# Moving a head's accumulator copy from ScalarE to VectorE in a fused attention and mixture kernel

## The diff under test

The copy of `AC` to `sums` for heads 0 to 14 is taken from ScalarE's stream and put into VectorE's, directly behind the reduction of the last maximum unit that TensorE issues in slot 2 of the next head. It waits for the same two semaphores and releases the same one. The number of units issued up to a slot is moved into a function, with the same value as before. The two partial takes of the last head stay on ScalarE.

```diff
+    def issued_by(slot):
+        return min(AHEAD - (-(slot * (NU_ALL - AHEAD)) // ((HALVES - 1) * SL - GAP)), NU_ALL)
...
-            def take_sums(h):
-                act.wait_ge(pv_done, (h + 1) * NT + PVC)
-                act.wait_ge(y_stored[h % 2], 64 * (h // 2 + 1))
-                s.activation(sums[h % 2][:, :], AC[:, :], ACT.Copy).then_inc(acc_free, 1)
...
                     if i == 3 and m == HALVES - 1:
                         take_half(0)
-                    elif i == 3 and m >= 2 and fresh(m):
-                        take_sums(m // 2 - 1)
...
+            def take_sums(h):
+                dve.wait_ge(pv_done, (h + 1) * NT + PVC)
+                dve.wait_ge(y_stored[h % 2], 64 * (h // 2 + 1))
+                v.tensor_copy(sums[h % 2][:, :], AC[:, :]).then_inc(acc_free, 1)
+            takes = {issued_by((2 * h + 2) * SL + VLAG) - 1: h for h in range(H - 1)}
...
                 for k in range(m * UNITS + 1, min((m + 1) * UNITS + 1, NU_ALL)):
                     max_unit(k)
+                    if k in takes:
+                        take_sums(takes[k])
...
-                    ratio = (m * SL + slot + 1) * (NU_ALL - AHEAD), (HALVES - 1) * SL - GAP
-                    due = range(issued, min(AHEAD - (-ratio[0] // ratio[1]), NU_ALL))
+                    due = range(issued, issued_by(m * SL + slot + 1))
```

## What the kernel has to compute

```python
xn  = layernorm(x, ln_g, ln_b)            # x: 1024 x 128
xfn = layernorm(xf, tln_g, tln_b)         # xf: 6404 x 96
q = (xn @ q_w + q_b).reshape(B, T, 16, 8)
k = (xfn @ k_w + k_b).reshape(B, N, 16, 8)
v = (xfn @ v_w + v_b).reshape(B, N, 16, 8)
att = einsum('bthd,bnhd->btnh', q, k) / sqrt(8)
w = softmax(att, axis=2)
y = einsum('btnh,bnhd->bthd', w, v).reshape(B, T, 128)
x = x + y
x = x + mixture_ffn(x)
```

## Where the time went without the edit

| | |
|---|---|
| time, median of 3 | 1120.23 us (1119.37 to 1121.29) |
| profiled execution, its own time | 1120.79 us |
| its span | 1118.9 us |
| granted TensorE clock, mean | 0.988 |
| PE busy | 1070.9 us (96%) |
| DVE (VectorE) busy | 1018.7 us (91%) |
| ACT (ScalarE) busy | 951.2 us (85%) |
| POOL (GpSimd) busy | 105.8 us (9%) |
| VectorE maximum units, L973 | x832, busy 927.7 us |
| ScalarE exponentials, L788 | x1600, busy 865.1 us |

### Its profile

How to read it: one execution, slowest core, us unless ns; L and a number is a source line. 1 busy time by engine, 2 the same in 40 slices (tenths; PEclk the granted TensorE clock), 3 DMA queues, 4 the chain that set the end, 5 groups by cost and what they waited for, 6 DMA issues and landing times.

```text
span 1118.9 us, 25575 instructions
## 1 busy us (share of the span) xinstructions
PE 1070.9 (96%) x10309; PEld 335.4 (30%) x10309; DVE 1018.7 (91%) x1131; ACT 951.2 (85%) x1768; POOL 105.8 (9%) x208
## 2 busy tenths in 40 slices
PE   3885999999999999999999999999999999999998
PEld 1541222222222222222222222222222222234466
DVE  7899999999999999999999999999999999934643
ACT  2760899999999999999999999999999999987521
POOL 6760000000000000000000000000000000000232
PEclk9996899999999999999999999999999999999999
DMA  5432014111111111111111111010202020010000
GB/s 159 142 123 67 9 43 95 37 38 34 39 35 39 35 39 34 39 35 39 34 40 35 40 30 44 25 49 18 56 18 56 18 56 5 8 41 1 1 1 19
DMA packets 50537, 46.94 MB, mean 42 GB/s; under 512 B 24884, under 2 KB 41638, under 8 KB 50292
## 3 DMA queue, kind: packets, MB, share of 16 engines
q1 hardware_dynamic: 49467, 45.25, 14.8%
q10 hardware_dynamic: 952, 0.07, 0.1%
HBM read 36.44 MB, written 8.45 MB: 40 GB/s over the span
## 4 chain that ended last, share of the span: by engine, by line
PE 45%; ACT 37%; DVE 14%; issue 3%; DMA 0%; POOL 0%; ACTq 0%; DVEq 0%
ACT probs L788 37%; PE AC L1334 18%; DVE space L973 11%; PE PS L1322 11%; PE PS L1260 6%; PE PS L1493 2%; PE PS L1518 1%; PE PS L1506 1%; PE PS L1453 1%; DVE bn L910 1%; DVE space L884 0%; DMA x_sb<-in_x 0%; PE PS L1476 0%; PE PS L1520 0%; PE PS L1356 0%
## 5 line engine op out<-in xcount | busy, mean ns | idle before, releaser
L973 DVE TENSOR_REDUCE space<-PS 128x2 f32<-128x984 f32 (+1 forms) x832 | 927.7, 1182 | 16.4 <-PE PS L1260 16.2
L788 ACT ACTIVATE probs<-PS 128x512 f32<-128x512 f32 x1600 | 865.1, 597 | 42.1 <-PE PS L1322 19.7
L1334 PE MATMUL AC<-probs,v_head 128*32 128x256 f32 x6400 | 507.7, 391 | 0.0
L1260 PE MATMUL PS<-k_op,q_max 64*128 64x492 bf16 (+1 forms) x1664 | 478.2, 389 | 18.2 <-DVE space L973 17.6
L1322 PE MATMUL PS<-q_exp,k_op 64*128 64x512 bf16 x1600 | 489.7, 383 | 4.6 <-ACT probs L788 4.6
L1334 PEld LDWEIGHTS AC<-probs,v_head 128*32 128x32 f32 x6400 | 128.1, 108 | 312.7 <-ACT probs L788 286.0
L1322 PEld LDWEIGHTS PS<-q_exp,k_op 64*128 64x128 bf16 x1600 | 107.5, 101 | 338.9 <-ACT probs L788 320.2
L1260 PEld LDWEIGHTS PS<-k_op,q_max 64*128 64x128 bf16 x1664 | 99.7, 109 | 49.3 <-DVE space L973 34.8
L597 POOL TENSOR_TENSOR mparts_all<-negmax,zero 128x4 bf16<-128x4 f32 x32 | 6.4, 199 | 799.3 <-DVE negmax L983 799.3
L822 ACT ACTIVATE k_op<-k_op 128x512 f32<-128x512 f32 x16 | 10.0, 627 | 31.7 <-DVE k_op L1139 31.7
L1139 DVE TENSOR_TENSOR k_op<-PS,space 128x1024 f32<-128x1024 f32 x16 | 19.5, 1224 | 14.4 <-PE PS L1493 14.3
(11 more groups left out here) (188 smaller groups left out, 378.1 us busy)
## 6 DMA issues: line engine op xcount, KB each, us to landing
k_op<-k_parts SPq DMA_DIRECT2D x60, 192.0 KB
k_parts<-space SPq DMA_DIRECT2D x12, 384.0 KB, 2.9
k_op<-k_parts SPq DMA_DIRECT2D x30, 120.0 KB
q_max<-q_parts SPq DMA_DIRECT2D x64, 56.0 KB
q_exp<-q_parts SPq DMA_DIRECT2D x64, 56.0 KB
k_op<-k_parts SPq DMA_DIRECT2D x30, 96.0 KB
k_op<-k_parts SPq DMA_DIRECT2D x60, 32.0 KB
q_parts<-space SPq DMA_DIRECT2D x7, 256.0 KB, 3.2
```

The costliest lines, as they stand in the source:

```text
L788: s.activation(probs_n[:, (2 * i + g) % PB, :], ST[:, n % 3, :], ACT.Exp).then_inc(exp_done, 1)
L973: v.tensor_reduce(blockmax[m // 2 % 2][:, a:a + 2, kb], MU[:, n % 2 * 2:n % 2 * 2 + 2, 0:w], axis=AX.X, op=ALU.max).then_inc(mx_done, 1)
L1260: ins = p.matmul(MU[:, n % 2 * 2 + g, 0:w], q_max[m % NQ][rows, :].rearrange("r (p c) -> r c p", c=HA)[:, 2 * i + g, :], k_op[par][rows, n ...
L1334: ins = p.matmul(AC[32 * q:32 * q + VW, a0:a0 + HALF // 2], v_head[m // 2 % 2][:, j, :], probs_n[:, j % PB, c0:c0 + HALF // 2], start=(i = ...
```

## Expected

The prediction took VectorE to bound the heads: 56.6 + 0.61 = 57.2 us a head against 56.95, 0.2 us more, 15 times, 3 us, giving 1123.3 us, with a range of 1119.0 to 1129.5.

## On the chip

The edit hardly moved the run time (-0.38%).

The kernel became faster: 1116.9 us (1116.43 to 1118.29) against 1121.1 us for the kernel before in the same rounds, a ratio of 0.9962 with an interval of 0.9948 to 0.9975, so 2.8 to 5.8 us less. The profiled execution took 1116.67 us against 1120.79 us.

A forecast was written before the change was run, and what follows sets the result against it.

The forecast's parts named there:

- VectorE sets the pace: Between takes of the sums, 26 VectorE reductions follow without a gap in 28.99 us; 56.6 us of work per head.
- 772 maximum units: Units counted in 763 slots, 50.6 a head; at 29.06 us per 26, VectorE has 56.6 us of work a head.
- The copy's price: A VectorE copy of 678 ns, overlapping neighbours by 70 ns, adds about 0.61 us, fifteen times.
- The idle stretch of VectorE: VectorE's 0.53 us wait for the maximum product just behind a take should vanish; if it stays, 1129 us.
- ScalarE gains 0.6 us a head, but only waits longer, since no unit gets cheaper: Removing fifteen ScalarE copies of 0.60 us frees ScalarE but saves the kernel no time.
- The rival: ScalarE, 96 exponentials in 53.56 us, is the pacemaker; 0.3 us a head comes back: 1116 us; chance of faster 0.15.

## Afterwards

### Why the prediction was wrong

The prediction of 1123.3 us held that VectorE sets the pace, so that a copy moved to VectorE must be paid: 0.2 us a head. The kernel took 1116.9 us, against 1121.1 us before the change.

**The main cause.** TensorE sets the pace of the heads. ScalarE's copy of 0.60 us between two exponentials delayed the next exponential, this kept the bank of scores that it reads busy, and a score product that needed this bank (the second of slot 4, the fifth of a head's 50 steps) waited 0.33 us for it: 13 times, 4.1 us in all, in the trace of the kernel before. With the copy on VectorE this wait is gone. With ScalarE's copy cut to 8 columns, and nothing given to VectorE, the kernel took 1117.33 us, the same gain; with an unused ScalarE copy added beside VectorE's, it took 1121.3 us, and the wait was back with 4.4 us. Two more products a head on TensorE, 0.42 us, made the changed kernel 6.7 us slower, and VectorE waited more for products (6.5 us instead of 4.6): TensorE had no room.

If TensorE's waits are taken out of the 14 heads between the first copy of sums and the last, the same rest stays in the four kernels in which its products are the same. What tells these four apart thus lies in those waits:

| kernel | 14 heads, us | TensorE's waits, us | rest, us |
|---|---|---|---|
| before | 797.3 | 4.1 + 0.9 | 792.3 |
| after | 795.1 | 1.9 + 1.0 | 792.2 |
| ScalarE's copy cut to 8 columns | 794.5 | 1.3 + 0.7 | 792.5 |
| after, with an unused ScalarE copy | 797.9 | 4.4 + 1.0 | 792.5 |
| after, with two more products a head | 801.0 | 1.5 + 1.3 | 798.2 |
| after, with a second VectorE operation | 802.1 | 5.1 | 797.0 |

The two more products add 6.0 us to the rest, their own 14 x 0.42 = 5.9 us. In the last kernel the rest is 4.8 us longer though TensorE's products are the same: a maximum product that waits for VectorE there no longer runs beside a score product, so the listed waits are only a part of what TensorE loses. VectorE leaves no such constant rest: 797.3 - 10.2 = 787.1 us before and, with the copies of 0.59 us taken off, 795.1 - 4.6 - 14 x 0.59 = 782.2 us after, for the same reductions.

**The step that failed: "VectorE sets the pace", read from reductions without a gap.** The prediction took 26 reductions in 28.99 us, one behind the other, for an engine at its limit. They were held to TensorE's slots: consecutive reductions started 1.112 us apart there, and right behind the new copy, with a backlog, 1.088 us apart. An instruction that starts 24 ns later overlaps its neighbour a little less and leaves no gap that the timeline would show. With some 50 reductions a head that is about 1.2 us of hidden room, an estimate from these two spacings, beside the idle 0.7 us (10.2 us from 175 to 972 us) that was seen. TensorE, meanwhile, was called busy for 755.1 of 760 us from 200 to 960 us, VectorE for 750.2 and ScalarE for 730.7; the prediction never looked at TensorE's own idle time.

**A wrong count in the same step.** The prediction put 772 maximum units (one reduction each) in 763 slots. The code has 832 - 64 = 768. VectorE's work, by the same sum, is then 56.25 us a head and not 56.6, its idle time 0.7 us and not 0.4; with the right count even this model gives 56.25 + 0.61 = 56.9 us, no change against 56.95, and not slower. It would still have missed where the gain comes from.

**The copy's price was right, what it costs the kernel was not.** It takes 0.59 us of VectorE's stream, 0.61 were forecast. But VectorE's room took most of it: by profile the changed kernel needs 56.79 us a head, the one without any full copy 56.75. At this place there is no room for more: a second operation of the same length right behind the copy made the changed kernel 9 us slower, by holding TensorE up 0.6 us a head shortly behind it, while VectorE still idled 3.6 us from 175 to 972 us.

**The idle stretch of VectorE, 0.53 us behind a copy of sums, vanished as forecast**, but it was largely an effect of the same lateness, not a cost: the unit behind the doubled value products of slot 4 came late because TensorE had stood still before it. With ScalarE's copy cut to 8 columns, and nothing else moved, it shrank from 0.53 to 0.18 us.

**"ScalarE gains 0.6 us a head, but only waits longer, since no unit gets cheaper" was the wrong sentence.** ScalarE does wait longer, 12.6 us instead of 10.3 from 175 to 972 us. What counted was not its total, but its lateness at one place where TensorE needed a bank.

**The rival**, that ScalarE is the pacemaker and 0.3 us a head comes back, named 1116 us and came close in time, by luck: it said that the distance of VectorE's reductions can shrink a little, which it did, behind a ScalarE that sets the pace, which it doesn't. An unused ScalarE copy cost 4.8 us and not 15 x 0.5 = 7.5 us, and a second VectorE operation, which should have fitted beside ScalarE's work, cost 9 us.

The Trainium skill, Perfetto Trace Analysis, section Optimization Strategies, says that where the matmul engine is idle waiting for others, those that block it should be optimized. The trace agrees: of TensorE's 5.0 us of waiting in the heads before, 4.1 us were for ScalarE, and these went.

What stays open: the heads in the two profiles differ by 2.2 us, the timed executions by 2.8 to 5.8 us. In the profiles another 1.5 us lies before the first exponential (114.40 and 112.91 us), in unchanged code; over the six kernels profiled this moment lies between 112.8 and 117.1 us. Whether part of that belongs to the change can't be told from single profiles. Executions at one granted clock, 0.988, point to the heads as the larger part: seven such executions of the kernel before have a median of 1119.3 us (1119.1 to 1120.9), and the two of the changed kernel took 1116.7 and 1116.8 us, 2.5 us less.

### What to carry to other kernels

Where three engines are each busy 96 to 99% of a stage, a row of instructions without gaps doesn't show which one is the pacemaker: compare the start-to-start distance in the steady stretch with that in a stretch with backlog, and list what each engine waited for. The one whose waits, taken off the time, leave the same rest in most kernels with the same work for it is the suspect; then give it a little more work at a place away from the change, and see whether all of it is paid and the others wait more. Added work that is paid doesn't alone name the pacemaker: the second VectorE operation was paid too, because it came late at one place. Work moved off an engine is worth at most what its lateness cost the pacemaker at that place (0.33 us), and not its own length (0.60 us); here 2.2 / 14 = 0.16 us a head were left of it. And count the work per period from the code with the real tile numbers before comparing two sums that differ by 1%.

### What the runs showed of the hardware

- VectorE reductions of 128x984 from the banks of maximum scores keep a length of 1182 ns in the records, whether they start 1.112 us apart (paced by TensorE) or 1.088 us apart (with backlog): the length of an instruction doesn't tell that it was held up.
- A 128x512 copy out of the accumulators took 681 ns on VectorE and 605 ns on ScalarE, and 0.59 us of VectorE's stream.
- TensorE's weight loads show waits of 281 + 263 us for ScalarE in the kernel before from 175 to 972 us, and 279 + 264 us in the kernel after. They say little of the time: the waits of the products themselves were 5.0 and 2.9 us, and these explain the difference of the heads.
- TensorE's weight loads were busy 201.9 of 760 us, 27%, from 200 to 960 us in the kernel after, where 0.42 us more of products a head was paid in full. The Trainium skill, Perfetto Trace Analysis, section Identifying the Most-Contended Engine, judges TensorE's headroom by MFU, the share of its peak arithmetic, and by the busy share of its weight loads. By the 27% alone there would have been room; here the measurement decides.
